# A graph layer's loop: the order of transposes and products on TensorE, and the banks of its prologue

## The chip, the cores and the metric

The kernel runs on one core of one Trainium2 chip. Times are microseconds of device time of that core, the median over runs of the whole program. A core has TensorE (PE), VectorE (DVE), ScalarE (ACT), GpSimd (POOL) and SyncE (SP, which here issues the DMAs). They run on their own, each in the order of its program, and wait for each other on semaphores.

## The reference

Two layers on a graph of 4096 nodes with 256 features. The change touches the first, a graph attention layer with four heads:

```python
h = inputs @ W                                       # 4096 x 256
hr = h.reshape(N, F_OUT, H)                          # 64 features, 4 heads
e = s_src[:, None, :] + s_dst[None, :, :]            # two dot products per node and head
e = jnp.where(e >= 0, e, ALPHA * e)                  # ALPHA = -0.2
att = jax.nn.softmax(e * adj[:, :, None], axis=1)
out = jnp.einsum('ijh,jfh->ihf', att, hr)
out = out.reshape(N, H * F_OUT) + bias + inputs @ res_w + res_b
x = layernorm(x + out)
```

The second layer (attention with top-p sparsification, two steps) comes after it, in two further stages of the kernel.

## The kernel before

The first stage ends near 1438 us in the profile. The work is cut into 128 **units** u: tile t = u // 4 of 128 nodes, and head h = u % 4. A unit's scores are a 128x4096 array in `ub[u % 3]`. Its way through the engines:

- ACT, `linear(u)` (L1013): the right 2560 columns of s_src + s_dst. DVE, `masked(u)`: the left 1536 columns (L1340), then over all 4096 the leaky step (L1342, needs `linear(u)`) and the product with the adjacency tile and row maximum (L1344), then the sign of the maximum (L1346). DVE takes up a buffer again when PE has turned unit u-3.
- ACT, `ex(u)` (L1019): the exponential with its sum, after `masked(u)`.
- PE, `turn(g)` (L806): transposes one chunk of 1024 columns, 8 matmuls, into one of three slots of two PSUM banks. A unit has NCH = 4 chunks; g = 4u + c. The first waits for `ex(u)`; each waits until the slot three back has been evacuated. g0 is 4u.
- ACT, `ev(g)` (L1026): evacuates that slot into `pt[g % PTR]`, PTR = 4.
- PE, `pv(g)` (L757): 8 products of that chunk with the features `h_s`, two matmul records each, accumulated over the unit in bank 6 or 7.

The evacuation waits, besides for its turn, for the buffer's last reader:

```python
ac.wait_ge(s_t, i + 1)
if gq >= PTR:
    ac.wait_ge(s_pv, gq - PTR + 1)
```

Once per tile come: on ACT `out_turned(t)` (L1060), which waits for all 16 `pv` of the tile and is issued in the next unit with u % 4 = 0 after two evacuations; on PE `turn_back(t)` (L765 to L770) in that unit and `turn_x` (L783); in the unit with u % 4 = 1 `rows` on PE (L796, L789), and on ACT `ev_y0` (L1052) and `ev_rows` (L1042, L1043); on DVE `post_a` (L1314 to L1324) and `post_b` (L1329) after the units with u % 4 = 2 and 3.

ACT's order in a unit is ex(u), ev_y0 and ev_rows where due, linear(u+2), four evacuations (with out_turned after the second where due), ev_x where due. PE's order is rows where due, pv(g0-2), pv(g0-1), four turns, turn_x where due, pv(g0), pv(g0+1), turn_back where due. So two of the four pv of a unit are done in the next.

Ahead of the loop is a prologue. PE computes 32 `features(t)` (L722), which ACT copies to `h_s` and `ssc` (L1001, L1002), interleaved with 16 `broadcast(i)` (L714), which ACT copies to `sd_s` (L997), pairs of features behind each broadcast from the fifth on, and the last seven (25 to 31) at the end. In between ACT issues linear(0) to linear(2) and ex(0), ex(1). When all features are computed, SP loads `u10`, for which PE's loop waits. A product of two weights, w1·w2 (L733), goes to bank 0 and is copied at L1067.

Of the kernel before, what the change touches and what calls it, by code (L numbers as in the profile page):

```python
# [10 lines left out]
ACT = mybir.ActivationFunctionType  # L11
# [15 lines left out]
def gat_topp_kernel(nc, xT, x, adj, adjTb, Wp, WT, aT, res_w, bias, res_b, ident, sel,  # L27
                    W1, W2T, W3T, U1T, U2T, ln_g, ln_b, out):
    N = adj.shape[0]
    NT = N // 128  # L30
    TBK = min(8, NT)
    NCH = NT // TBK
    CW = TBK * 128
    NL = N // 512
# [28 lines left out]
    with ctx:  # L63
# [18 lines left out]
        def bank(b, n=1):  # L82
            return ps[:, 512 * b:512 * (b + n)]

        def sem(name):
            return ctx.enter_context(nc.semaphore(name))
# [25 lines left out]
        ssc = cst.take(NT, 4)  # L112
# [10 lines left out]
        h_s = r0.take(NT, 256)  # L123
# [8 lines left out]
        mkq0 = r0.take(2, 128)  # L132
# [3 lines left out]
        xT_s = b0[:, HR + N:HR + 3 * N].rearrange("p (k n) -> p k n", k=2)  # L136
        p0 = Region(b0, r0.at - 1024)
        WA = p0.take(2, 264)
# [5 lines left out]
        w1s = p0.take(256)  # L144
        w2s = p0.take(64)
# [96 lines left out]
        s_mc = sem("s_mc")  # L242
# [11 lines left out]
        s_hc = sem("s_hc")  # L254
# [46 lines left out]
        i = 0  # L301
# [14 lines left out]
        def turned(u):  # L316
            return slot_of[u * NCH + NCH - 1] + 1
# [373 lines left out]
        def _(pe):  # L691
            mm = nc.tensor.matmul
            pe.wait_ge(s_c, 16 * 4)
            for h in range(4):
                for k in range(2):
                    o = bank(0)[:, k * 8 + 2 * h:k * 8 + 2 * h + 2]
                    last = mm(o, WTs[0:64, h, k * 128:(k + 1) * 128], aTs[0:64, 2 * h:2 * h + 2], start=True, stop=True)
            last.then_inc(s_wa, 1)
            pe.wait_ge(s_wab, 1)
            for c in range(NL):  # L700
# [3 lines left out]
                for k in range(2):  # L704
                    last = mm(bank(1 + c % 2)[0:40, :], WD[:, k, :], xT_s[:, k, c * 512:(c + 1) * 512],
                              start=(k == 0), stop=(k == 1))
# [9 lines left out]
                last.then_inc(s_sd, 1)  # L716

            def features(t):
                if t >= 3:
                    pe.wait_ge(s_hc, 2 * (t - 2))  # L720
                for k in range(2):
                    last = mm(bank(5 + t % 3)[:, 0:264], xT_s[:, k, t * 128:(t + 1) * 128], WA[:, k, :],  # L722
                              start=(k == 0), stop=(k == 1))
                last.then_inc(s_pm, 1)

            features(0)
            pe.wait_ge(s_lo, NL)
            pe.wait_ge(s_sel, 1)
# [1 line left out]
                broadcast(i)  # L730
            pe.wait_ge(s_w1, 16 * 2)
            for k in range(2):
                last = mm(bank(0)[:, (k + 1) * 64:(k + 2) * 64], w1s[0:64, k * 128:(k + 1) * 128], w2s[0:64, :],  # L733
                          start=True, stop=True)
            last.then_inc(s_m, 1)
            for i in range(NL // 2, 2 * NL):
                broadcast(i)
                for t in groups[i]:
                    features(t)
# [8 lines left out]
            def pv(gq):  # L748
                u, c = divmod(gq, NCH)
                t, h = divmod(u, 4)  # L750
                pe.wait_ge(s_ev, slot_of[gq] + 1)
                if h == 0 and c == 0 and t >= 2:
                    pe.wait_ge(s_po, t - 1)
                for b in range(TBK):
                    j = c * TBK + b
                    half = slice(64 * (b % 2), 64 * (b % 2) + 64)
                    last = mm(bank(6 + t % 2)[half, 128 * h:128 * h + 128], h_s[:, j, 64 * h:64 * h + 64],  # L757
                              pt[:, gq % PTR, b, :], start=(j < 2), stop=(j >= NT - 2))
                last.then_inc(s_pv, 1)

            def turn_back(t):
                pe.wait_ge(s_ot, t + 1)
                pe.wait_ge(s_xtl, 16 * (t + 1))
                y = bank(6 + t % 2)[:, 256:512]
                mm(y, ident_s, bb, start=True, stop=False)  # L765
                for k in range(2):
                    mm(y, xtl[:, k, :], RW[:, k, :], start=False, stop=(k == 1))
                for h in range(4):
                    for d in range(2):
                        last = mm(bank(6 + t % 2)[:, 64 * h:64 * h + 64], ots[:, 128 * h:128 * h + 128],  # L770
                                  ident_s[:, 64 * d:64 * d + 64], start=(d == 0), stop=(d == 1))
                last.then_inc(s_of, 1)

            def slot0(i):
                if i >= 3:
                    pe.wait_ge(s_ev, i - 2)
                return bank(2 * (i % 3), 2)

            def turn_x(t):
                pe.wait_ge(s_ya, t + 1)  # L780
                b = slot0(xslot[t])
                for k in range(2):
                    last = nc.tensor.transpose(b[:, k * 128:(k + 1) * 128], ys[:, t % 2, k * 128:(k + 1) * 128],  # L783
                                               ident_s)
                last.then_inc(s_t, 1)

            def keys(t, o):
                for k in range(2):
                    last = mm(o, mkq0[:, k, :], xts[:, k, :], start=(k == 0), stop=(k == 1))  # L789
                return last  # L790

            def rows(t):
                pe.wait_ge(s_ev, xslot[t] + 1)
                b = slot0(gslot[t])
                for k in range(2):
                    mm(b[:, 0:512], xts[:, k, :], u10[:, k, :], start=(k == 0), stop=(k == 1))  # L796
                keys(t, b[:, 512:640]).then_inc(s_t, 1)

            def turn(gq):
                u, c = divmod(gq, NCH)  # L800
                if c == 0:
                    pe.wait_ge(s_x, u + 1)
                o = slot0(slot_of[gq])
                for b in range(TBK):
                    j = c * TBK + b
                    last = nc.tensor.transpose(o[:, b * 128:(b + 1) * 128],  # L806
                                               ub[:, u % UB, j * 128:(j + 1) * 128], ident_s)
                last.then_inc(s_t, 1)

            pe.wait_ge(s_gu, 16 * 2)  # L810
            for u in range(NU):
                g0 = u * NCH
                if u % 4 == 1 and u >= 9:
                    rows((u - 9) // 4)
                if u >= 1:
                    pv(g0 - 2)
                    pv(g0 - 1)
                for c in range(NCH):
                    turn(g0 + c)
                if u % 4 == 0 and u >= 8:  # L820
                    turn_x((u - 8) // 4)
                pv(g0)
                pv(g0 + 1)
                if u >= 4 and u % 4 == 0:
                    turn_back(u // 4 - 1)
# [4 lines left out]
            for t in range(NGX, NT):  # L830
# [4 lines left out]
                last = keys(t, bank(6)[:, 128 * (t - NGX):128 * (t - NGX) + 128])  # L835
# [148 lines left out]
        def _(ac):  # L984
            act = nc.scalar.activation
# [6 lines left out]
            def broadcast_ev(i):  # L992
                h, c = divmod(i, NL // 2)
                ac.wait_ge(s_sd, i + 1)
                if i == 3 * NL // 2:
                    ac.wait_ge(s_bb, 1)
                act(sd_s[:, h, c * 1024:(c + 1) * 1024], bank(1 + 2 * (i % 2), 2), ACT.Copy).then_inc(s_sdc, 1)  # L997

            def features_ev(t):
                ac.wait_ge(s_pm, t + 1)  # L1000
                act(h_s[:, t, :], bank(5 + t % 3)[:, 0:256], ACT.Copy).then_inc(s_hc, 1)  # L1001
                act(ssc[:, t, :], bank(5 + t % 3)[:, 256:264].rearrange("p (h e) -> p h e", e=2)[:, :, 0],  # L1002
                    ACT.Copy).then_inc(s_hc, 1)

            def linear(u):
                t, h = divmod(u, 4)
                if u >= UB:
                    ac.wait_ge(s_t, turned(u - UB))
                if u <= 1:
                    ac.wait_ge(s_sdc, NL // 2 * (u + 1))  # L1010
                if u == 0:
                    ac.wait_ge(s_hc, 2)
                act(ub[:, u % UB, LSP:N], sd_s[:, h, LSP:N], ACT.Identity,  # L1013
                    bias=ssc[:, t, h:h + 1]).then_inc(s_e, 1)

            def ex(u):
                ac.wait_ge(s_u, u + 1)
                b = ub[:, u % UB, :]
                act(b, b, ACT.Exp, bias=nm[:, u % 4:u % 4 + 1], accum_out=zp[:, u % 16:u % 16 + 1]).then_inc(s_x, 1)  # L1019
# [44 lines left out]
                broadcast_ev(i)  # L1064
            linear(0)
            ac.wait_ge(s_m, 1)
            act(mkq0[:, :, 0:64], bank(0)[:, 64:192].rearrange("p (k n) -> p k n", k=2), ACT.Copy).then_inc(s_mc, 1)  # L1067
            for i in range(NL // 2, 2 * NL):
                broadcast_ev(i)
                if i == 2 * NL - 1:  # L1070
                    linear(2)
                for t in groups[i]:
                    features_ev(t)
                if i == NL - 1:
                    linear(1)
                if i == NL + 2:
                    ex(0)
            for t in groups[2 * NL]:
                features_ev(t)
                if t == NT - 4:  # L1080
                    ex(1)
            for u in range(NU):
                if u >= 2:
                    ex(u)
# [549 lines left out]
```

## Time and profile before

| | us |
|---|---|
| median of 3 runs | 3947.09 (3944.65 to 3949.58) |
| the profiled execution's own time | 3949.58 |
| its span | 3947.7 |
| PE busy | 3601.9 (91%) |
| DVE busy | 3572.2 (90%) |
| ACT busy | 3065.4 (78%) |

Busy times are over the whole span, with three stages in it. The rows below are of the first stage; a row of the timeline merges instructions of one line that follow each other.

### The profile page before, as it was taken

How to read it: one execution, taken by the hardware profiler on the slowest of the kernel's cores; microseconds unless marked ns; L12 is line 12 of the kernel's file. 1: busy time of each engine (PE TensorE's matmuls, PEld its weight loads, DVE VectorE, ACT ScalarE, POOL GpSimd, SP SyncE). 2: the span in 40 equal slices, each digit the busy share in tenths (PEclk: the TensorE clock that was granted, in tenths of full speed). 3: DMA queues.
4: the chain of work that ended last, by engine and by line, in shares of the span. 5: the costliest groups of instructions: out<-in, count | busy, mean ns of one | idle time of the engine just before them, and what ended most of it. 6: DMA issues, size and time to landing. Idle time of an engine off the chain costs nothing.

```text
span 3947.7 us, 66296 instructions
## 1 busy us (share of the span) xinstructions
PE 3601.9 (91%) x25368; PEld 3037.3 (77%) x25368; DVE 3572.2 (90%) x6240; ACT 3065.4 (78%) x3107; POOL 1337.5 (34%) x1508
## 2 busy tenths in 40 slices
PE   8888888888888859999999989999999999999993
PEld 5777777777777748787777768888887888888883
DVE  4999999999999969999999499999999899999994
ACT  6999999999999955555555378888888788888870
POOL 0000000000000001111111155555655569999996
PEclk9999999999999989999999999999999999999996
DMA  2112112112112140000000333333333433333331
GB/s 107 51 56 83 56 56 83 56 56 83 56 56 83 56 133 15 17 17 17 21 17 19 116 92 97 99 100 97 96 101 105 132 114 119 119 115 116 114 101 42
DMA packets 155870, 302.98 MB, mean 77 GB/s; under 512 B 16666, under 2 KB 117274, under 8 KB 151298
## 3 DMA queue, kind: packets, MB, share of 16 engines
q1 hardware_dynamic: 155522, 298.49, 23.6%
q8 instruction: 201, 3.29, 0.3%
q14 instruction: 147, 1.20, 0.1%
HBM read 256.67 MB, written 41.75 MB: 76 GB/s over the span
## 4 chain that ended last, share of the span: by engine, by line
DVE 50%; PE 21%; ACT 16%; POOL 7%; issue 4%; DMA 1%; DVEq 0%; SPq 0%; ACTq 0%; POOLq 0%; PEldq 0%; PEld 0%
DVE b L1344 12%; DVE b L1342 12%; PE ps L872 8%; PE ps L945 6%; DVE b L1395 4%; ACT b L1191 4%; ACT b L1192 4%; DVE b L1562 3%; DVE b L1340 3%; DVE b L1453 3%; DVE b L1451 3%; DVE b L1432 2%; POOL b L584 2%; ACT b L1172 2%; POOL b L581 2%
## 5 line engine op out<-in xcount | busy, mean ns | idle before, releaser
L872 PE MATMUL ps<-b 128*128 128x257 f32 x4096 | 911.6, 382 | 21.1 <-DMA b<-in_adjTb 11.9
L945 PE MATMUL ps<-b 128*128 128x257 f32 x4096 | 903.1, 380 | 0.0
L872 PEld LDWEIGHTS ps<-b 128*128 128x128 f32 x4096 | 776.8, 190 | 146.7 <-DMA b<-in_adjTb 13.2
L945 PEld LDWEIGHTS ps<-b 128*128 128x128 f32 x4096 | 772.0, 190 | 113.4 <-ACT b L1129 0.8
L806 PE MATMUL ps<-cb,b 128*128 128x128 f32 x4096 | 507.0, 280 | 199.6 <-ACT b L1019 161.2
L806 PEld LDWEIGHTS ps<-cb,b 128*128 128x128 f32 x4096 | 456.5, 144 | 248.7 <-ACT b L1019 184.1
L1342 DVE SCALAR_TENSOR_TENSOR b<-b 128x4096 f32<-128x4096 f32 x128 | 566.5, 4426 | 13.4 <-ACT b L1013 9.1
L1344 DVE CUSTOM_DVE_ANT_0 b<-b 128x4096 f32<-128x4096 f32 x128 | 566.4, 4425 | 4.4
L547 POOL TENSOR_TENSOR cb<-cb 128x1 f32<-128x1 f32 x32 | 39.4, 1232 | 1395.0 <-DVE cb L1324 1395.0
L1026 ACT ACTIVATE b<-ps 128x1024 f32<-128x1024 f32 x512 | 490.9, 1063 | 9.5 <-PE ps L806 9.4
L1019 ACT ACTIVATE b<-b 128x4096 f32<-128x4096 f32 x128 | 482.0, 3766 | 3.7 <-DVE b L1346 3.1
L757 PE MATMUL ps<-b 128*64 128x128 f32 x8192 | 482.3, 275 | 0.0
L757 PEld LDWEIGHTS ps<-b 128*64 128x64 f32 x8192 | 443.9, 137 | 24.9 <-ACT b L1026 10.8
L1432 DVE SCALAR_TENSOR_TENSOR b<-b 128x4096 f32<-128x4096 f32 x99 | 445.8, 4503 | 3.5
L1191 ACT ACTIVATE b<-b 128x4096 fp8e4<-128x4096 f32 x93 | 345.0, 3709 | 7.9 <-ACT b L1143 5.7
L1192 ACT ACTIVATE b<-b 128x4096 fp8e4<-128x4096 f32 x93 | 344.9, 3709 | 3.0
L1562 DVE SCALAR_TENSOR_TENSOR b<-b 128x4096 f32<-128x4096 f32 x64 | 287.5, 4492 | 42.9 <-issue 30.9
L1013 ACT ACTIVATE b<-b 128x2560 f32<-128x2560 f32 x128 | 315.3, 2464 | 3.6
L1259 ACT ACTIVATE b<-ps 128x1024 f32<-128x1024 f32 x256 | 242.1, 1031 | 59.4 <-PE ps L931 59.3
L931 PE MATMUL ps<-cb,b 128*128 128x128 f32 x2048 | 242.3, 278 | 44.0 <-DVE b L1562 42.5
L931 PEld LDWEIGHTS ps<-cb,b 128*128 128x128 f32 x2048 | 231.8, 143 | 55.4 <-DVE b L1562 51.1
L1172 ACT ACTIVATE b<-b 128x4096 f32<-128x4096 f32 x64 | 237.0, 3704 | 25.1 <-DVE b L1381 19.9
(194 smaller groups left out, 4899.1 us busy)
## 6 DMA issues: line engine op xcount, KB each, us to landing
b<-in_adjTb SPq DMA_DIRECT2D x256, 512.0 KB, 3.8
b<-in_adj SPq DMA_DIRECT2D x32, 2048.0 KB, 8.5
h_d<-b SPq DMA_DIRECT2D x64, 128.0 KB, 1.8
b<-h_d SPq DMA_DIRECT2D x64, 128.0 KB, 2.6
b<-in_xT SPq DMA_DIRECT2D x4, 1024.0 KB, 9.7
b<-in_xT SPq DMA_DIRECT2D x32, 128.0 KB, 8.3
gx_d<-b SPq DMA_DIRECT2D x32, 128.0 KB, 1.8
X_d<-b SPq DMA_DIRECT2D x32, 128.0 KB, 8.3
```

Of the source, the lines that this page charges most:

```text
L757: last = mm(bank(6 + t % 2)[half, 128 * h:128 * h + 128], h_s[:, j, 64 * h:64 * h + 64], pt[:, gq % PTR, b, :], start=(j < 2), stop=(j >= ...
L806: last = nc.tensor.transpose(o[:, b * 128:(b + 1) * 128], ub[:, u % UB, j * 128:(j + 1) * 128], ident_s)
L872: last = mm(b[:, 0:XA], aj[:, q % AJR, e, :], xf[:, j, :], start=(j == 0), stop=(j == NT - 1))
L931: last = nc.tensor.transpose(o[:, b * 128:(b + 1) * 128], scores(s, t)[:, j * 128:(j + 1) * 128], ident_s)
L945: last = mm(o[:, 0:XA], at[:, q % ATR, b, :], xa[:, j, :], start=(j == 0), stop=(j == NT - 1))
L1019: act(b, b, ACT.Exp, bias=nm[:, u % 4:u % 4 + 1], accum_out=zp[:, u % 16:u % 16 + 1]).then_inc(s_x, 1)
L1026: act(pt[:, gq % PTR].rearrange("p a b -> p (a b)"), bank(2 * (i % 3), 2)[:, 0:CW], ACT.Copy).then_inc(s_ev, 1)
L1191: alink(act(junk, e, ACT.Sign, bias=neg, accum_out=C, saturate=False))
L1192: alink(act(junk, e, ACT.Relu, bias=neg, accum_out=S, saturate=False))
L1342: link(v.scalar_tensor_tensor(out=b, in0=b, scalar=SLOPE, in1=b, op0=ALU.mult, op1=ALU.max))
L1344: link(v.tensor_tensor_reduce(out=b, in0=b, in1=adj_s[t % 2], scale=1.0, scalar=-3.0e38, op0=ALU.mult, op1=ALU.max, accum_out=nm[:, u % 4: ...
L1432: link(v.scalar_tensor_tensor(out=VN, in0=E, scalar=mid, in1=E, op0=ALU.is_gt, op1=ALU.mult, accum_out=G))
```

## The change

In the loop PE's order becomes three turns, pv(g0-2), the fourth turn, pv(g0-1). In the prologue the features rotate through two banks (5, 6) instead of three (5, 6, 7), w1·w2 goes to bank 7, and on ACT ex(1) moves from behind feature 28 to behind the last pair of features (23, 24), with linear(2) right behind it instead of ahead of that pair.

```diff
             def features(t):
-                if t >= 3:
-                    pe.wait_ge(s_hc, 2 * (t - 2))
+                if t >= 2:
+                    pe.wait_ge(s_hc, 2 * (t - 1))
                 for k in range(2):
-                    last = mm(bank(5 + t % 3)[:, 0:264], xT_s[:, k, t * 128:(t + 1) * 128], WA[:, k, :],
+                    last = mm(bank(5 + t % 2)[:, 0:264], xT_s[:, k, t * 128:(t + 1) * 128], WA[:, k, :],
...
             for k in range(2):
-                last = mm(bank(0)[:, (k + 1) * 64:(k + 2) * 64], w1s[0:64, k * 128:(k + 1) * 128], w2s[0:64, :],
+                last = mm(bank(7)[:, k * 64:(k + 1) * 64], w1s[0:64, k * 128:(k + 1) * 128], w2s[0:64, :],
...
                     rows((u - 9) // 4)
+                for c in range(3):
+                    turn(g0 + c)
                 if u >= 1:
                     pv(g0 - 2)
+                turn(g0 + 3)
+                if u >= 1:
                     pv(g0 - 1)
-                for c in range(NCH):
-                    turn(g0 + c)
                 if u % 4 == 0 and u >= 8:
                     turn_x((u - 8) // 4)
                 pv(g0)
...
             def features_ev(t):
                 ac.wait_ge(s_pm, t + 1)
-                act(h_s[:, t, :], bank(5 + t % 3)[:, 0:256], ACT.Copy).then_inc(s_hc, 1)
+                act(h_s[:, t, :], bank(5 + t % 2)[:, 0:256], ACT.Copy).then_inc(s_hc, 1)
...
             for i in range(NL // 2, 2 * NL):
                 broadcast_ev(i)
-                if i == 2 * NL - 1:
-                    linear(2)
                 for t in groups[i]:
                     features_ev(t)
                 if i == NL - 1:
                     linear(1)
                 if i == NL + 2:
                     ex(0)
+                if i == 2 * NL - 1:
+                    ex(1)
+                    linear(2)
             for t in groups[2 * NL]:
                 features_ev(t)
-                if t == NT - 4:
-                    ex(1)
```

The other copies out of the moved banks follow them (L1002, L1067).

## Rows read from the trace of the kernel before

**Rows 1.** The page's first part: busy us (share of the span) and instructions, by engine.

```profile
PE 3601.9 (91%) x25368; PEld 3037.3 (77%) x25368; DVE 3572.2 (90%) x6240; ACT 3065.4 (78%) x3107; POOL 1337.5 (34%) x1508
```

**Rows 2.** Waits from 120 to 1380 us: us in total, times, longest us.

```profile
PE ps L806 <- ACT b L1019: 151.5, 89, 2.1
...
ACT b L1042 <- PE ps L789: 42.8, 29, 1.8
...
ACT b L1019 <- DVE b L1346: 2.7, 10, 0.3
...
ACT b L1026 <- PE ps L806: 0.8, 2, 0.5
```

**Rows 3.** Timeline of DVE: start us, us, engine line op, and the idle time before.

```profile
799.86 1.01 DVE L1340 TENSOR_SCALAR b<-b 128x1536 f32<-128x1536 f32 x1
...
832.27 1.01 DVE L1340 TENSOR_SCALAR b<-b 128x1536 f32<-128x1536 f32 x1
...
842.31 1.01 DVE L1340 TENSOR_SCALAR b<-b 128x1536 f32<-128x1536 f32 x1
```

**Rows 4.** Timeline of ACT, one tile's four units.

```profile
800.77 3.84 ACT L1019 ACTIVATE b<-b 128x4096 f32<-128x4096 f32 x1
...
826.51 2.47 ACT L1013 ACTIVATE b<-b 128x2560 f32<-128x2560 f32 x1
828.84 3.80 ACT L1026 ACTIVATE b<-ps 128x1024 f32<-128x1024 f32 x4
832.45 3.79 ACT L1019 ACTIVATE b<-b 128x4096 f32<-128x4096 f32 x1
...
836.14 2.51 ACT L1013 ACTIVATE b<-b 128x2560 f32<-128x2560 f32 x1
...
842.81 3.84 ACT L1019 ACTIVATE b<-b 128x4096 f32<-128x4096 f32 x1
...
848.40 0.60 ACT L1042 ACTIVATE b<-ps 128x512 f32<-128x512 f32 x1 [1.39 <-PE ps L789]
...
849.29 2.44 ACT L1013 ACTIVATE b<-b 128x2560 f32<-128x2560 f32 x1
```

**Rows 5.** Timeline of PE in the unit with u % 4 = 0 and behind it.

```profile
836.38 2.84 PE L806 MATMUL ps<-cb,b 128*128 128x128 f32 x24 [1.69 <-ACT b L1019]
839.61 1.09 PE L806 MATMUL ps<-cb,b 128*128 128x128 f32 x8 [0.39 <-ACT b L1026]
...
840.96 1.97 PE L757 MATMUL ps<-b 128*64 128x128 f32 x32
842.86 0.70 PE L765 MATMUL ps<-b,cb 128*128 128x256 f32 x2
...
848.30 1.97 PE L757 MATMUL ps<-b 128*64 128x128 f32 x32
```

**Rows 6.** Timeline of ACT and PE at the end of the stage.

```profile
1407.16 3.73 ACT L1019 ACTIVATE b<-b 128x4096 f32<-128x4096 f32 x1
...
1411.03 3.71 PE L806 MATMUL ps<-cb,b 128*128 128x128 f32 x32 [1.56 <-ACT b L1019]
1412.16 3.78 ACT L1026 ACTIVATE b<-ps 128x1024 f32<-128x1024 f32 x4 [1.18 <-PE ps L806]
...
1427.50 0.44 PE L783 MATMUL ps<-cb,b 128*128 128x128 f32 x2
```

**Rows 7.** Timeline of PE: four of its longest pauses before transposes in this stage.

```profile
326.76 2.84 PE L806 MATMUL ps<-cb,b 128*128 128x128 f32 x24 [2.07 <-ACT b L1019]
...
369.22 5.38 PE L806 MATMUL ps<-cb,b 128*128 128x128 f32 x32 [2.09 <-ACT b L1019]
...
666.41 2.84 PE L806 MATMUL ps<-cb,b 128*128 128x128 f32 x24 [1.94 <-ACT b L1019]
...
1435.83 0.69 PE L783 MATMUL ps<-cb,b 128*128 128x128 f32 x2 [3.14 <-DVE b L1329]
```

**Rows 8.** Busy us (instructions) of each engine in one stretch, with PE's granted clock.

```profile
1434.00:1436.00 2.00, 0.17 (x1) 0.17 (x2) 1.04 (x4) 0.00 (x0) 0.55 (x1) 0.57 0.00 0
```

**Rows 9.** Timeline of ACT, PE and SP at the start of the loop.

```profile
60.06 1.16 PE L722 MATMUL ps<-b 128*128 128x264 f32 x4 [1.09 <-ACT b L1002]
...
68.10 2.42 ACT L1013 ACTIVATE b<-b 128x2560 f32<-128x2560 f32 x1
...
70.91 5.61 PE L722 MATMUL ps<-b 128*128 128x264 f32 x24 [0.90 <-ACT b L1002]
...
76.55 0.90 SPq L337 DMA_DIRECT2D b<-in_U1T  x2
...
80.61 6.33 PE L806 MATMUL ps<-cb,b 128*128 128x128 f32 x32 [4.09 <-DMA b<-in_U1T]
...
95.27 3.74 ACT L1019 ACTIVATE b<-b 128x4096 f32<-128x4096 f32 x1
```

More of the change, by code:

```diff
@@ L1000, in features_ev @@
                 ac.wait_ge(s_pm, t + 1)
-                act(h_s[:, t, :], bank(5 + t % 3)[:, 0:256], ACT.Copy).then_inc(s_hc, 1)
-                act(ssc[:, t, :], bank(5 + t % 3)[:, 256:264].rearrange("p (h e) -> p h e", e=2)[:, :, 0],
+                act(h_s[:, t, :], bank(5 + t % 2)[:, 0:256], ACT.Copy).then_inc(s_hc, 1)
+                act(ssc[:, t, :], bank(5 + t % 2)[:, 256:264].rearrange("p (h e) -> p h e", e=2)[:, :, 0],
                     ACT.Copy).then_inc(s_hc, 1)
@@ L1066, in _ @@
             ac.wait_ge(s_m, 1)
-            act(mkq0[:, :, 0:64], bank(0)[:, 64:192].rearrange("p (k n) -> p k n", k=2), ACT.Copy).then_inc(s_mc, 1)
+            act(mkq0[:, :, 0:64], bank(7)[:, 0:128].rearrange("p (k n) -> p k n", k=2), ACT.Copy).then_inc(s_mc, 1)
             for i in range(NL // 2, 2 * NL):
                 broadcast_ev(i)
-                if i == 2 * NL - 1:
-                    linear(2)
                 for t in groups[i]:
```

## The prediction

> **What bounds the kernel now.** The page comes first: DVE and PE are both busy for about nine tenths of the span, ACT for less [rows 1]. That average covers three stages, so the second reading is the waits of the stage that the change touches, 120 to 1380 us [rows 2]. DVE has no row of its own there: it waits for nothing worth listing. ACT waits for DVE ten times, 2.7 us in all, and 29 times for TensorE at the rows of g·x, 42.8 us. PE has the long pauses, 151.5 us of them before the transposes of L806, each ended by an exponential (L1019). The third reading gives the cycle of four units (one tile t, four heads): DVE starts L1340 at 799.86 and again at 842.31, so 42.45 us [rows 3]; the same exponential of ACT starts at 800.77 and 842.81, 42.04 us, of which 1.4 are a wait for PE [rows 4]. So DVE sets the pace, and ACT, which is busy nearly without a gap, has 42.45 - 42.04 = 0.4 us of slack per cycle. That is the number of this case: whatever makes ACT wait more than 0.4 us per cycle makes ACT the bound. PE has slack in time but not in order, and its order is what is changed.
>
> **The unit as it is now.** Take a plain unit (u mod 4 = 2 or 3) and count from the start of linear(u+2) on ACT, which is where ex(u) has ended. ACT: linear 2.33 us, four evacuations in 3.61 (0.90 each), then the next exponential with its accumulator, together 836.14 - 826.51 = 9.63 [rows 4]. PE: it has done pv(g0-2) and pv(g0-1) before ex(u) ended; it starts turn 0 at +0.24, three turns take 0.93 each, turn 3 waits for the first evacuation until +3.47, and two pv take 1.90, 0.95 each [rows 5]. From the start of a turn until ACT starts on its result 1.13 us pass [rows 6]. Turn 3 from +3.47 gives 4.60, and ACT wants it at 2.33 + 2.71 = 5.04: ACT never waits.
>
> **The change in the steady loop, step by step.** No instruction of the loop is added or removed; PE's order becomes turn 0, 1, 2, pv(g0-2), turn 3, pv(g0-1). What counts is who waits for pv(g0-1). PTR is 4 and a unit has four chunks, so the evacuation of chunk 3 writes the pt buffer that pv(g0-1) reads, and L1025 makes it wait for exactly that pv; out_turned waits for it too (L1055).
> Plain unit: turns to +3.03, pv(g0-2) to 3.98, turn 3 to 4.91 (the first evacuation has long freed its banks), pv(g0-1) starts at 4.95 or so and reaches ACT 1.13 later, at 6.08. ACT wanted to start at 5.04: it waits 1.04 us. Queued behind it on ACT are ex(u+1) and linear(u+3); with ex(u+1) waits PE's next turn, with linear DVE's second operation. So the unit takes 9.63 + 1.04 = 10.67 us against 842.31 - 832.27 = 10.04 on DVE: ACT is the bound [rows 3]. Two such units per cycle: +2.1.
> Unit u mod 4 = 0: out_turned is issued after two evacuations, at 2.33 + 1.80 = 4.13, and now waits until 6.08: +1.95.
> Unit u mod 4 = 1: ACT reaches its rows at 6.67 + 1.95 + 3.96 = 12.58, counted from the linear before, and PE is ready with them at 6.22 (after the transpose of L783) + 1.90 (two pv) + 5.44 (turn_back and rows, 848.30 - 842.86) = 13.56, seen by ACT at 13.66 [rows 4, 5]. The wait is 1.08 where it was 1.39, and linear starts at 14.55 where it was 849.29 - 836.14 = 13.15. Then turn 3 waits for the first evacuation until 18.02, and pv(g0-1) behind it reaches ACT at 20.12, where 19.59 was wanted: +0.53. Both units together: 1.40 + 0.53 = +1.93.
> ACT's cycle is then 42.04 + 1.93 + 2.08 = 46.05 us, 3.6 over DVE's.
>
> **The clock.** In a plain unit PE now goes from pv(g0-1) through pv(g0) and pv(g0+1), 2.8 us, and then waits for ACT's last evacuation, ex and the next turn, which start 1.13, 0.90 and 3.93 us after one another from the start of pv(g0-1): 5.96. Its pause is 5.96 - 2.83 = 3.13 us where it was 1.69, three times a cycle (before the units 2, 3 and 0; in unit 1 the rows stand right ahead of the turns). What does a pause do? All pauses of this stage under 2 us, some 80, are followed by transposes at full clock (24 in 2.84); of the nine with 2.07 to 2.10, six are followed by 32 transposes in 5.38 us, against 3.71 at full clock; the one of 3.14 near the stage's end is followed by transposes at half clock [rows 5 to 8]. So a pause of 3.13 drops the clock in between six of nine cases and all of them; I take five in six, the middle. Its price: 5.38 - 3.71 = 1.67 us, all of it in the chain turns - pv - ev3. The upper bound is the first unit, 32 transposes in 6.33 us after an idle stretch of 4.09: 2.62 [rows 9]. Below, zero. The sum takes 3 x 5/6 x 1.67 = +4.2 us: 50.25 per cycle.
> The Trainium skill (TensorE: Matmul & The Clock Gate, section "Why this matters for your kernels") wants no long idle stretch of TensorE between bursts of matmuls, because it brings the engine back to half rate. The row of 3.14 agrees; taken as a rule for every one of the pauses it would give 3 x 1.67 = 5.0 and a cycle of 51.05, 25 us more over the stage.
>
> **The start.** Before, ACT went from linear(2) at 68.10 through six features to ex(1), and PE filled its three banks with the last three features under it, so its last feature ended at 76.5, where SP issues the load of u10 [rows 9]. Now ACT has two features (0.7), ex(1) (3.7) and linear(2) (2.4) ahead of feature 25: 74.9. PE has computed 25 and 26 by then; the other five take 0.9 each (24 records, six features, in 5.61) from about 75.5 on: 80.0. The load, and the first turn behind it, come 3.5 later. At linear(1) and ex(0), where PE now runs on while ACT is away (it waited 1.09 at 60.06), it has a bank less in hand, one feature of 0.9 each time: +1.7. The edit of the bank of w1·w2 costs nothing: the same two products at the same place in PE's order, and nothing waits for bank 7 there. ex(2), now at 95.27 [rows 9], comes about 5.4 later. Bounds: 0 to 8.
> **The end.** The last two units have no linear to cover the wait: ev3 starts 5.77 after the turns instead of 3.8, +1.4 net of what DVE gave away there, and PE has six pv behind the last turns instead of four, 2 x 0.95 = 1.9: +3.3 [rows 6].
>
> **The sum.** From ex(2) at 95.27 to ex(126) at 1407.16 there are 31 cycles, 1311.9 us [rows 6, 9]. After: 31 x 50.25 = 1557.8, less 2.0 because the first has no rows: 1555.8, so +243.9. With start and end +252.6. The two stages behind start later and are otherwise the same instructions. The profiled execution took 3949.6 with a span of 3947.7; its own time + 252.6 = 4202, and the median of the runs lies 2.5 lower: 4200.
>
> **The rivals.**
> *The clock holds* (22%): pauses of 3.13 do nothing. For it: three of the nine pauses of 2.07 to 2.10 were followed by full clock [rows 7]. Against it: the only one as long. 31 x 46.05 - 2 - 1311.9 = +113.7, with start and end +122: 4070.
> *Every pause at the long price* (12%): the half clock lasts until the pv are done. For it: the first unit's turns, which stayed slow for 6 us. Cycle 46.05 + 3 x 2.62 = 53.9, +357 for the stage, 4311.
> *DVE stays the bound* (6%), the case that ends on the other side: one mechanism, ev3 not held by pv(g0-1). It decides at 0.4 us of ACT waiting per cycle. If PE were through with pv(g0-1) before 5.04, the new order would only bring the turns of unit 1 forward by the 1.9 us of the two pv that stood between rows and turns, which ACT, with its evacuations due at 2.33 behind linear, has no use for. DVE's 42.45 stay, and of start and end only the 3.5 of the late load are sure: 3951, within 0.2%; faster by more would take 8 us that no row offers. For it: ACT L1026 waits for PE now 0.8 us in all, two times [rows 2]. Against it: it does so because the pv are done before ex ends, and L1025 with a ring of four chunks.
> The forecast has 60%.
>
> **Numbers.** Range 4060 to 4290: it takes in nearly all of the case in which the clock holds and the forecast's own range, 4130 to 4270 (pauses from two in three at 1.67, less a slow stretch that begins inside the pause, to all of them at about 2.3). A measurement of this kernel tells 0.2%, 8 us, from no change. Faster 0.02, same 0.02, slower 0.96.
>
> **What the profile after will show.** ACT L1026 waits for PE L757, about 1.0 us or more in two units of four and 0.5 in a third, some 90 waits where none is listed now; ACT L1060 waits for L757, 1.9 us; PE L806 waits for L1019 about 3.1 us each; DVE L1342 waits for ACT L1013 in the steady loop; the cycle between two L1340 of the same head is 46 (clock holds) to 54. Transposes in groups of 24 with 2.84 us tell a held clock, above 4 a fallen one. If DVE's cycle is still 42.45, the reading of the ring is wrong. If the cycle is 46 the clock price was wrong; if over 54, PE itself, slow, has become the bound.

## The result and the profile after

| | before | after |
|---|---|---|
| median of the runs, us | 3948.31 (3944.65 to 3949.58) | 4187.79 (4183.75 to 4192.62) |
| span of the profiled execution, us | 3947.7 | 4188.8 |
| DVE busy, share of the span | 90% | 85% |
| end of the first stage (ACT's copy to `kr` behind it), us | 1438.27 | 1678.75 |

The changed kernel is slower: ratio 1.0609, 95% interval 1.059 to 1.0627, +239.5 us. The two stages behind take the same time as before (4188.8 - 1678.75 = 2510.1 against 3947.7 - 1438.27 = 2509.4), so all of it is in the first stage, +240.5 us.

The page's first part, busy us by engine. The instructions are as many as before on every engine (compare [rows 1]). Of PE's 111 us more, 110 are in the first stage, most of them transposes at half clock (50 groups with 1.90 us more each, see below).

```profile
PE 3713.3 (89%) x25368; PEld 3118.6 (74%) x25368; DVE 3575.3 (85%) x6240; ACT 3082.3 (74%) x3107; POOL 1337.3 (32%) x1508
```

The waits of the stage, 120 to 1640 us (us in total, times, longest). Against [rows 2], where ACT waited for DVE ten times and for L757 never, ACT now waits for L757 143 times, 220 us in all (L1062 is out_turned, L1028 the evacuation), and DVE waits for linear (L1015) 92 times. The pauses of PE before the turns are nearly as many and nearly twice as long (3.1 us each where they were 1.7).

```profile
PE ps L806 <- ACT b L1021: 286.0, 92, 3.4
DVE b L1343 <- ACT b L1015: 126.1, 92, 3.6
ACT b L1062 <- PE ps L757: 111.0, 31, 4.1
ACT b L1028 <- PE ps L757: 109.0, 112, 2.1
...
ACT b L1044 <- PE ps L789: 31.1, 30, 1.0
```

ACT's timeline over plain units and the unit with u % 4 = 0, the counterpart of [rows 4]. From linear to linear 850.57, 861.35 and 872.14: 10.79 us per unit, with the wait of 1.01 before the fourth evacuation in each. In the unit from 872.14 on the wait of out_turned is 3.54, and not the 1.87 that it is at full clock in a run below: PE's turns ahead of it ran slow.

```profile
850.57 2.42 ACT L1015 ACTIVATE b<-b 128x2560 f32<-128x2560 f32 x1
852.90 2.83 ACT L1028 ACTIVATE b<-ps 128x1024 f32<-128x1024 f32 x3
856.74 1.02 ACT L1028 ACTIVATE b<-ps 128x1024 f32<-128x1024 f32 x1 [1.01 <-PE ps L757]
...
861.35 2.43 ACT L1015 ACTIVATE b<-b 128x2560 f32<-128x2560 f32 x1
...
867.52 1.02 ACT L1028 ACTIVATE b<-ps 128x1024 f32<-128x1024 f32 x1 [1.01 <-PE ps L757]
...
872.14 2.42 ACT L1015 ACTIVATE b<-b 128x2560 f32<-128x2560 f32 x1
...
879.92 0.60 ACT L1062 ACTIVATE b<-ps 128x512 f32<-128x512 f32 x1 [3.54 <-PE ps L757]
...
887.61 0.60 ACT L1044 ACTIVATE b<-ps 128x512 f32<-128x512 f32 x1 [1.04 <-PE ps L789]
```

PE's timeline of the same units (compare [rows 5]). Three turns, one pv, the fourth turn without a wait for the evacuation, then three pv; pv(g0-1) starts at 855.54 and the evacuation of chunk 3 1.20 us later, at 856.74. The pause is 3.12 where it was 1.69. The second group of 24 transposes took 2.84, the third 4.51.

```profile
850.72 2.84 PE L806 MATMUL ps<-cb,b 128*128 128x128 f32 x24 [3.12 <-ACT b L1021]
853.49 1.09 PE L757 MATMUL ps<-b 128*64 128x128 f32 x16
854.51 1.09 PE L806 MATMUL ps<-cb,b 128*128 128x128 f32 x8
855.54 2.84 PE L757 MATMUL ps<-b 128*64 128x128 f32 x48
861.50 2.84 PE L806 MATMUL ps<-cb,b 128*128 128x128 f32 x24 [3.12 <-ACT b L1021]
...
872.29 4.51 PE L806 MATMUL ps<-cb,b 128*128 128x128 f32 x24 [3.12 <-ACT b L1021]
```

The granted clock (third column from the end, ahead of the DMA share and GB/s) in the stretches of 2 us over that third group:

```profile
872.00:874.00 2.00, 1.71 (x12) 1.71 (x13) 1.85 (x4) 2.00 (x3) 0.00 (x0) 0.80 0.04 8
874.00:876.00 2.00, 2.00 (x11) 2.00 (x10) 1.34 (x1) 2.00 (x3) 0.00 (x0) 0.50 0.00 0
876.00:878.00 2.00, 2.00 (x23) 1.57 (x22) 2.00 (x1) 0.38 (x1) 0.00 (x0) 0.85 0.00 0
```

The start and the end of the stage (compare [rows 9, 6]). PE waited 5.09 us for ACT's copy of feature 25, computed the last five features in 7.39 us, and began its turns at 87.46; ex(2) starts at 101.58 instead of 95.27. ex(126) starts at 1642.40 instead of 1407.16.

```profile
75.85 7.39 PE L722 MATMUL ps<-b 128*128 128x264 f32 x20 [5.09 <-ACT b L1004]
...
87.46 5.35 PE L806 MATMUL ps<-cb,b 128*128 128x128 f32 x32 [4.22 <-DMA b<-in_U1T]
...
101.58 3.70 ACT L1021 ACTIVATE b<-b 128x4096 f32<-128x4096 f32 x1
...
1642.40 3.70 ACT L1021 ACTIVATE b<-b 128x4096 f32<-128x4096 f32 x1
...
1657.03 4.26 PE L806 MATMUL ps<-cb,b 128*128 128x128 f32 x24 [3.12 <-ACT b L1021]
```

So the stage's 240.5 us, but for a rounding of 0.1, are 6.3 before ex(2), 1540.8 - 1311.9 = 228.9 over the 31 cycles, and 5.2 behind ex(126). The mean cycle is 1540.8 / 31 = 49.70 us.

### The profile page after: what moved, and what is told of

Its sections match the earlier page's. It is cut to its first block, busy times and chain, and to the rows that moved or that the text cites. A ratio compares the mean times of both kernels' runs of the same rounds, so it can differ in the third digit from the quotient of the medians.

```text
span 4188.8 us, 66296 instructions
## 1 busy us (share of the span) xinstructions
PE 3713.3 (89%) x25368; PEld 3118.6 (74%) x25368; DVE 3575.3 (85%) x6240; ACT 3082.3 (74%) x3107; POOL 1337.3 (32%) x1508
## 4 chain that ended last, share of the span: by engine, by line
PE 41%; ACT 24%; DVE 22%; POOL 7%; issue 5%; DMA 1%; DVEq 0%; SPq 0%; ACTq 0%; POOLq 0%; PEldq 0%; PEld 0%
PE ps L806 13%; ACT b L1021 9%; PE ps L874 7%; PE ps L757 7%; PE ps L947 5%; DVE b L1396 4%; ACT b L1192 4%; ACT b L1193 4%; DVE b L1563 3%; ACT b L1028 3%; DVE b L1454 3%; DVE b L1452 3%; DVE b L1433 2%; POOL b L584 2%; ACT b L1173 2%
## 5 line engine op out<-in xcount | busy, mean ns | idle before, releaser
L806 PE MATMUL ps<-cb,b 128*128 128x128 f32 x4096 | 599.3, 309 | 322.9 <-ACT b L1021 298.5
L806 PEld LDWEIGHTS ps<-cb,b 128*128 128x128 f32 x4096 | 535.2, 160 | 370.2 <-ACT b L1021 321.5
L1028 ACT ACTIVATE b<-ps 128x1024 f32<-128x1024 f32 x512 | 499.2, 1021 | 136.3 <-PE ps L757 117.9
L757 PE MATMUL ps<-b 128*64 128x128 f32 x8192 | 516.8, 278 | 0.0
L757 PEld LDWEIGHTS ps<-b 128*64 128x64 f32 x8192 | 448.0, 139 | 54.8 <-issue 40.9
L1015 ACT ACTIVATE b<-b 128x2560 f32<-128x2560 f32 x128 | 310.6, 2427 | 3.6
L1260 ACT ACTIVATE b<-ps 128x1024 f32<-128x1024 f32 x256 | 242.2, 1031 | 59.2 <-PE ps L933 59.1
L933 PE MATMUL ps<-cb,b 128*128 128x128 f32 x2048 | 242.6, 278 | 43.9 <-DVE b L1563 42.5
L933 PEld LDWEIGHTS ps<-cb,b 128*128 128x128 f32 x2048 | 232.1, 143 | 55.2 <-DVE b L1563 50.8
```

The costliest lines, as they stand in the source:

```text
L806: last = nc.tensor.transpose(o[:, b * 128:(b + 1) * 128], ub[:, u % UB, j * 128:(j + 1) * 128], ident_s)
L933: last = nc.tensor.transpose(o[:, b * 128:(b + 1) * 128], scores(s, t)[:, j * 128:(j + 1) * 128], ident_s)
L1028: act(pt[:, gq % PTR].rearrange("p a b -> p (a b)"), bank(2 * (i % 3), 2)[:, 0:CW], ACT.Copy).then_inc(s_ev, 1)
```

## The experiments

Unless said otherwise "before" is the kernel before, run on the same chip beside each (median 3947.9 to 3948.4).

**The loop's order alone.** The changed loop with the prologue of before.

```diff
-                if u >= 1:
-                    pv(g0 - 2)
-                    pv(g0 - 1)
-                for c in range(NCH):
-                    turn(g0 + c)
+                for c in range(3):
+                    turn(g0 + c)
+                if u >= 1:
+                    pv(g0 - 2)
+                turn(g0 + 3)
+                if u >= 1:
+                    pv(g0 - 1)
```

> Only the order of the loop is changed; the prologue is that of before. Theory (evacuation of chunk 3 and out_turned wait for pv(g0-1), and the longer pause lowers TensorE's clock): all but the start of the loss is here. The changed kernel's ex(2) starts 6.3 us later than before's, so 4188 - 6 = 4182, and the cycle stays 49.7 us. Rival (two banks for the features and the moved exponential leave ACT and DVE out of step for the whole stage): well under 4180, nearer to 3950.

Measured 4178.57, ratio 1.0581 (1.0565 to 1.0597), +230.5. The loop's order is 96% of the loss. The rival of a prologue that leaves the loop out of step is out. The rest, 9 us, is more than the 6 expected; the next run has it too.

**The prologue alone.** The changed kernel with the loop of before (the diff above, reversed).

> Only the prologue is changed; the loop's order is that of before. Theory: DVE's L1342 of unit 3 starts 5.9 us later and the loop behind it runs at DVE's pace as before, so 3948 + 6 = 3954. Rival 1 (the lateness is made up within the loop): 3948. Rival 2 (the loop stays out of step): over 4000.

Measured 3957.07, ratio 1.0024 (1.0015 to 1.0033), +9.0; the stage ends 9.7 us later. 230.5 + 9.0 = 239.5, the whole difference: the two parts of the change add up.

**Only two banks.** Before, with the features in two banks; ACT's order as it was.

```diff
-                if t >= 3:
-                    pe.wait_ge(s_hc, 2 * (t - 2))
+                if t >= 2:
+                    pe.wait_ge(s_hc, 2 * (t - 1))
...
-                    last = mm(bank(5 + t % 3)[:, 0:264], xT_s[:, k, t * 128:(t + 1) * 128], WA[:, k, :],
+                    last = mm(bank(5 + t % 2)[:, 0:264], xT_s[:, k, t * 128:(t + 1) * 128], WA[:, k, :],
...
```

> The kernel before with the features in two banks instead of three; the order of ACT, the bank of w1 w2 and the loop are those of before. It splits the start's loss of 9 us, measured with the whole new prologue. Theory: with ex(1) where it was, PE loses one feature's time at linear(1), ex(0) and ex(1), 0.9 us each: 3948 + 2.7 = 3951. Rival (the banks are all of the start's loss): 3957.

Measured 3954.55, ratio 1.0018 (1.0009 to 1.0027), +6.2, by the trace's stage end +5.1. It lies between theory and rival: the banks are about two thirds of the start's loss of 9.0, and the rest comes with the moved exponential (which no run moves alone).

**Filling the pause.** The changed kernel with matmuls that nothing uses, behind pv(g0+1) in three units of four.

```diff
+                if u % 4 != 0 and u < NU - 1:
+                    o = slot0(slot_of[g0 + NCH])
+                    for b in range(16):
+                        mm(o[:, (b % 8) * 128:(b % 8 + 1) * 128], ident_s, h_s[:, b, 0:128], start=True, stop=True)
```

> The changed kernel with 16 more matmuls on TensorE behind pv(g0+1) in the units with u % 4 not 0, written into the slot that the next turn overwrites; nothing waits for them. They take 1.9 us of the pause of 3.1. Theory: the pause of 1.2 us leaves the clock at full speed, the cycle is the 46.5 us of an undisturbed one (24.92 + 2 x 10.79 in the changed kernel's trace), 3.2 less than the mean of 49.7: 4188 - 31 x 3.2 = about 4088. Rival (the slow transposes cost nothing, as the ring's wait hides them, or the clock falls for another reason than the pause): 4188; a second rival (the extra matmuls delay the next turns): above 4188.

Measured 4127.9, ratio 1.0453 (1.0437 to 1.0469). More work on PE, and 60 us faster than the changed kernel: the rival that the clock costs nothing is out. But it isn't the 100 expected, and the profile says why, in PE's timeline: the added matmuls (L831) are two records each and take 3.7 us, more than the pause, so the turns start behind them and late; each plain unit is 11.2 us where it was 10.8.

```profile
874.46 2.84 PE L757 MATMUL ps<-b 128*64 128x128 f32 x48
877.23 3.84 PE L831 MATMUL ps<-b,cb 128*128 128x128 f32 x32
880.90 2.78 PE L806 MATMUL ps<-cb,b 128*128 128x128 f32 x24
```

**Filling it with half as many.** `range(8)` in place of `range(16)`.

> The run with extra matmuls again, with 8 instead of 16. Sixteen took 3.7 us, twice what was reckoned (two records each), more than the pause of 3.1, and pushed the turns of three units per cycle back by 0.4 us. Eight take 1.85, so the pause is 1.3. Theory: clock at full speed, no turn delayed, cycle 46.5: 4188 - 31 x 3.2 = 4088. Rival (the clock's fall costs less than the records say, and the first filler run's gain was all there is): 4128.

Measured 4092.85, ratio 1.0365 (1.0349 to 1.0381), 95 us under the changed kernel. In PE's and ACT's timelines the pause is 1.14 or 1.15, each group of 24 transposes takes 2.84, out_turned (L1066) waits 1.87 and the evacuation (L1032) 1.01. The cycle from 837.10 to 883.59 is 46.49, and the granted clock of the window from 120 to 1380 us is 1.00, where the changed kernel has 0.93. All 94 pauses of this kind are followed by 24 transposes in 2.84 us.

```profile
861.08 2.05 PE L831 MATMUL ps<-b,cb 128*128 128x128 f32 x16
864.28 2.84 PE L806 MATMUL ps<-cb,b 128*128 128x128 f32 x24 [1.15 <-ACT b L1025]
```

The window from 120 to 1380 us, with the granted clock third from the end, of this run and then of the changed kernel:

```profile
120.00:1380.00 1260.00, 1147.59 (x12559) 1019.42 (x12560) 1134.72 (x788) 1110.87 (x893) 33.91 (x27) 1.00 0.16 57
```

```profile
120.00:1380.00 1260.00, 1004.78 (x10566) 887.73 (x10566) 1064.10 (x732) 1040.71 (x835) 31.37 (x25) 0.93 0.15 53
```

```profile
837.10 3.73 ACT L1025 ACTIVATE b<-b 128x4096 f32<-128x4096 f32 x1
...
870.30 1.02 ACT L1032 ACTIVATE b<-ps 128x1024 f32<-128x1024 f32 x1 [1.01 <-PE ps L757]
...
881.03 0.60 ACT L1066 ACTIVATE b<-ps 128x512 f32<-128x512 f32 x1 [1.87 <-PE ps L757]
...
883.59 3.73 ACT L1025 ACTIVATE b<-b 128x4096 f32<-128x4096 f32 x1
```

This run splits the loss. The mean cycle of before, over the same 31 cycles, is 1311.9 / 31 = 42.3 us, and that of this run 46.5. So 3.2 us of the changed kernel's 49.70 are the clock, and 46.5 - 42.3 = 4.2 are ACT's waits for the two moved pv.

**Five pt buffers.** The changed kernel with a ring of five. The products of rows are of other numbers here: u10 is read from sd_s, and its load goes to the fifth buffer and isn't used.

```diff
-    PTR = 4
+    PTR = 5
...
-        u10 = r0.take(2, 512)
+        u10 = sd_s[:, 0, 0:1024].rearrange("p (a b) -> p a b", b=512)
+        u10d = pt[:, 4].rearrange("p a b -> p (a b)").rearrange("p (a b) -> p a b", b=512)
...
```

> The changed kernel with five pt buffers instead of four, so that the evacuation of chunk 3 waits for pv(g0-2) and no longer for pv(g0-1). To make room, u10 is read from other data (the first 1024 columns of sd_s), its load goes to the fifth buffer and is not used: the products of rows are of other numbers. Theory: plain units go back to 9.63 us on ACT, out_turned still waits 1.95, so ACT's cycle is 43.5 with a full clock; the pause is 2.2 to 2.5, which lowers the clock in up to half of the cases at 1.7 us each, 2.5 per cycle: between 3990 and 4065, 4020 as a middle. Rival (the ring is not what ev waits for): 4188.

Measured 4045.09, ratio 1.0239 (1.0223 to 1.0254), within the expected stretch: 143 of the 239 us are gone, with PE's order untouched. L1029 (the evacuation) has no wait for L758 (pv) left in the list; what stays is out_turned's wait (L1063) and the turns themselves where they are slow. Not all of the 143 us are the evacuation's waits: the pauses are shorter too, 2.0 and 2.6 us, and the slow groups of transposes are 27 with 43 us more in all, where the changed kernel has 51 with 96. By these rows some 54 us of the gain are the clock's, an estimate.

```profile
ACT b L1063 <- PE ps L758: 67.6, 29, 3.3
...
ACT b L1029 <- PE ps L807: 21.4, 29, 1.4
```

**The same ring in the kernel before.** The same diff on before, as a control, with the same other numbers in rows.

> Control: the kernel before with five pt buffers and the same replacement of u10 by other data as in the run with five buffers under the new order. Theory: before, ev never waits for pv, so nothing changes: 3948, within 4. Rival (the replacement itself moves the time): another number, which would then be taken off the other run.

Measured 3949.62, ratio 1.0001 (0.9991 to 1.0011). Neither the fifth buffer nor the replacement moves before.

**The new order in some units only.** Three kernels with before's prologue and the new order where `new` holds.

```diff
+                new = u % 4 >= 2
-                if u >= 1:
+                if u >= 1 and not new:
                     pv(g0 - 2)
                     pv(g0 - 1)
-                for c in range(NCH):
+                for c in range(3):
                     turn(g0 + c)
+                if u >= 1 and new:
+                    pv(g0 - 2)
+                turn(g0 + 3)
+                if u >= 1 and new:
+                    pv(g0 - 1)
```

> The kernel before with the new order of PE only in the units with u % 4 = 2 and 3. Theory: ACT's unit grows by 1.04 to 1.15 twice, 42.04 + 2.2 = 44.3 per cycle at full clock; the pauses before the units 3 and 0 are 3.13 and that before unit 2 stays 1.56, so about two thirds of the clock's 3.2 come too: 46.4, less 42.4, times 31: +124, 4072. At full clock it would be 4006. Rival (each unit alone is hidden by ACT's slack of 0.4): 3948.

Measured 4076.05, ratio 1.0319 (1.0302 to 1.0336), +128.1, as the theory had it.

With `u % 4 == 0`:

> The kernel before with the new order only in the units with u % 4 = 0. Theory: out_turned waits 1.95 more, the wait of ev_rows shrinks by 0.55, so ACT's cycle is 42.04 + 1.40 = 43.4, 1.0 over DVE's; pv(g0-2) and pv(g0-1) of the other units stay ahead of the exponential, so the pauses stay at 1.7 but the one before unit 0, where two pv are moved out: 1.7 + 1.9 = 3.6, which lowers the clock often, one third of the clock's 3.2: between 3980 at full clock and 4015; 4010. Rival (the wait for rows takes it all up): 3948 to 3955.

Measured 4048.28, ratio 1.0254 (1.0236 to 1.0271), +100.4, where 62 were expected and 67 was the upper end. The mechanism holds (L1066 waits 98.4 us, 29 times), the price doesn't. The pause before this unit is 3.43 us, and in the trace 30 of the 31 groups of transposes behind it are slow, by 1.97 on the average; "one third of the clock's 3.2" assumed that each pause costs alike.

```profile
887.99 5.38 PE L806 MATMUL ps<-cb,b 128*128 128x128 f32 x24 [3.43 <-ACT b L1025]
```

With `u % 4 == 1`:

> The kernel before with the new order only in the units with u % 4 = 1. Theory: the turns start 1.9 us earlier, which ACT cannot use, and ev of chunk 3 waits for pv(g0-1), +0.5, about ACT's slack of 0.4 per cycle; no pause grows before this unit, as rows stand ahead of its turns. 3948 to 3955, 3950. Rival (the earlier turns help): under 3944.

Measured 3954.99, ratio 1.0019 (1.0009 to 1.0029), +7.1, at the upper end of the expected. In ACT's timeline the cycle is 887.84 - 845.19 = 42.65 us, against ACT's 42.04 of [rows 4] and DVE's 42.45 of [rows 3]: the evacuation starts 0.6 late, 0.4 of it is ACT's slack, and the 0.2 left is what 31 cycles make 7 us of.

```profile
845.19 3.83 ACT L1025 ACTIVATE b<-b 128x4096 f32<-128x4096 f32 x1
...
857.26 1.03 ACT L1032 ACTIVATE b<-ps 128x1024 f32<-128x1024 f32 x1 [0.45 <-PE ps L757]
...
887.84 3.81 ACT L1025 ACTIVATE b<-b 128x4096 f32<-128x4096 f32 x1
```

The three together give 128.1 + 100.4 + 7.1 = 235.6 for the 230.5 of the loop alone. That they nearly add up is in part luck, as two things cancel. Each part has the slack of 0.4 us to itself, which makes the sum 2 x 0.4 x 31 = 25 us smaller; and the parts have 62 slow groups of transposes with 125 us more, where the whole has 50 with 95, which makes it 30 larger.

**A way to gain.** Two kernels from before try what the reading of it offers: ACT's wait for its rows, 1.4 us per cycle, is slack that could be turned into a better split of the scores. turn_back and rows are moved ahead of pv(g0) and pv(g0+1) in the unit with u % 4 = 0.

```diff
-                if u % 4 == 1 and u >= 9:
-                    rows((u - 9) // 4)
...
-                pv(g0)
-                pv(g0 + 1)
                 if u >= 4 and u % 4 == 0:
                     turn_back(u // 4 - 1)
+                if u % 4 == 0 and 8 <= u < NU - 1:
+                    rows((u + 1 - 9) // 4)
+                pv(g0)
+                pv(g0 + 1)
```

> The kernel before with turn_back and rows ahead of pv(g0) and pv(g0+1) in the unit with u % 4 = 0. Theory: ACT finds its rows ready and loses the wait of 1.4 us per cycle, so its slack over DVE grows from 0.4 to 1.8; DVE sets the pace, so the time stays: 3948 within 4. Rival (ACT's wait is on the path): 3948 - 31 x 1.4 = 3905. Rival 2 (the order of PE is as brittle here as it was for the two pv): over 3960.

Measured 3950.68, ratio 1.0005 (0.9996 to 1.0014): no change, as it should be while DVE sets the pace. But the slack did not grow to 1.8 either. The wait for the rows is gone from the list, and the evacuation now waits for its turn, 34.3 us in all against the 42.8 of [rows 2]: the wait has moved. And 13 groups of transposes behind pauses of 2.2 and 2.4 us are slow, 22 us in all, at no cost that the time shows.

```profile
ACT b L1026 <- PE ps L806: 34.3, 34, 1.4
```

With `LSP = 3 * N // 8 - 256` besides:

> The same with the border between DVE's and ACT's part of the scores moved from column 1536 to 1280 (LSP). L1340 takes 1.01 us for 1536 columns, linear 2.33 for 2560: DVE's cycle loses 4 x 0.17 = 0.7, ACT's gains 4 x 0.23 = 0.9 on 40.65. Theory: DVE 41.77, ACT 41.6, so 3948 - 31 x 0.68 = 3927. Rival (ACT without slack passes each delay on to DVE): 3948 or more.

Measured 3943.83, ratio 0.9989 (0.998 to 0.9998), 4.6 us faster, not 21. ACT's and DVE's timelines show both reasons. The four pv now stand between the rows and the next unit's turns, and the first evacuation there waits 0.79 us for a turn; and L1340 went from 1.01 to 0.88 us, not to 0.84. ACT's cycle is 883.62 - 841.28 = 42.34, so ACT is now the bound, and DVE waits for linear, 0.45 us in this cycle.

```profile
841.28 3.85 ACT L1019 ACTIVATE b<-b 128x4096 f32<-128x4096 f32 x1
...
849.71 3.78 ACT L1026 ACTIVATE b<-ps 128x1024 f32<-128x1024 f32 x4 [0.79 <-PE ps L806]
...
883.62 3.85 ACT L1019 ACTIVATE b<-b 128x4096 f32<-128x4096 f32 x1
```

```profile
858.48 0.88 DVE L1340 TENSOR_SCALAR b<-b 128x1280 f32<-128x1280 f32 x1
859.81 4.42 DVE L1342 SCALAR_TENSOR_TENSOR b<-b 128x4096 f32<-128x4096 f32 x1 [0.45 <-ACT b L1013]
```

It beats before by 0.1%. That is less than the 0.2% by which runs of this kernel differ, and no more than a sign. What a further move of the border would give wasn't tried.

## Why the prediction came out, point by point

- **DVE is the bound, with 0.4 us of slack on ACT.** Right. DVE's cycle in before is 42.44 to 42.47 us from the second cycle on; the 42.04 that were read off ACT are a cycle in which it catches up, and ACT's others go up to 42.93, with DVE's pace as their mean. The new order in unit 1 alone puts the number to the test: 0.6 us more on ACT lengthen the cycle by 0.2. Each edit that adds more than that costs more.
- **The evacuation of chunk 3 waits for pv(g0-1).** Right, and shown by the ring of five, where these waits are gone; in the run with the filled pause, at full clock, the 1.01 us stay. Predicted unit 10.67, measured 10.79. The listed wait of 1.01 doesn't compare with the predicted 1.04: it begins where the third evacuation ends, 0.12 behind the start that the fourth would have had, so the fourth starts 1.13 late. The difference comes from the changes between transposes and products: 8 transposes after products, or the reverse, start the next group 1.02 or 1.03 us later, where before's rows gave 0.95 and 0.93 within a long group, and the last pv reaches ACT after 1.20, not 1.13. Together these are 0.24 us; the first turn came 0.09 earlier than forecast (0.15 behind linear), and 0.04 had been allowed for. A reordered chain had been priced with the rates of unbroken groups. The evacuation has 112 waits where some 90 were forecast: behind slow turns that of chunk 2 waits too.
- **out_turned waits 1.95, ev_rows' wait shrinks to 1.08, unit 1 has 0.53.** The listed waits are 1.87, 1.04 and 0.45 at full clock, and they too begin a little behind the start that was due. The full-clock cycle was predicted as 46.05 and is 46.49 in the run with the filled pause, for the reason just given: the term was too small by 0.4, 14 us over the stage.
- **The pause.** Predicted 3.13, measured 3.12 and 3.13.
- **How often it lowers the clock, and for how much.** Here the prediction failed: this term was mis-sized in both factors. Five in six was taken; of the 94 pauses of 3.12 and 3.13 in the changed loop 50 were followed by slow transposes, 53%. The price was taken as 1.67; the mean is 1.90 (rows of 4.2 to 4.5 and of 5.38 for the 24 that take 2.84). 3 x 0.53 x 1.90 = 3.0, and the cycles differ by 49.70 - 46.49 = 3.2, where 4.2 was summed: -31 us over the stage. The two errors go against each other: the share was too high and the price too low.
- **The start.** Predicted +5.4 at ex(2), in bounds of 0 to 8; measured +6.3 there in the changed kernel, and 9.0 over the whole time with the prologue alone, outside the bounds. What failed is the price of the last five features: they were given 0.9 each, and took 7.39 us, because PE had waited 5.09 for ACT and came back slow (ACT's copies of them start 1.76, 1.72, 0.89 and 0.89 us apart); with the prologue alone it is 7.71 behind 5.10. The start also differs by some microseconds between executions: the first turn begins at 80.61 in before and at 78.18 in the run with the same prologue and the new loop, at 87.46 and 91.22 in the two with the new prologue. So 6.3 and 9.0 are two readings of one term.
- **The end.** Predicted +3.3, measured +5.2: the last group of turns is a slow one (4.26).
- **The sum.** 252.6 forecast, 240.5 measured in the stage: cycle 243.9 against 228.9 (+14 from the waits, -31 from the clock, and +2 because the forecast took off the first cycle's missing rows, which the mean of 49.70 has in it), start and end 8.7 against 11.5. Errors of opposite sign make the total look better than its parts; that much of it is luck.
- **The rivals.** "The clock holds" would have given 4070; the filled pause, which is that case by experiment, gives 4092.85. (The sum under "every pause at the long price" comes to 4313, not 4311.) "Every pause at the long price" is out with 53%. "DVE stays the bound" is out with 143 waits of ACT for L757.

## What to carry to other kernels

Before moving work on an engine that has idle time, ask which ring buffer or semaphore counts that work: here TensorE was idle 15% of the stage, and two products moved behind three transposes became what the next engine's evacuation waits for, because the ring held exactly one unit (143 waits, 220 us). Compare the new wait with the slack between the two busiest engines (0.4 us per cycle of 42), not with idle shares. And look at what a reordering does to the length of an engine's pauses: two fifths of this loss (95 of 239 us) came from TensorE coming back from longer pauses at half clock, and eight useless matmuls in the pause, in three units of four, gave them back.

## What the hardware showed that was not expected

A pause of the same length lowers the clock in some cases and not in others, and longer is not simply worse: counting groups of turns that took over 0.3 us more than at full clock, none of 85 behind pauses under 2.0 us in the kernel before; 20 of 65 behind 2.0 us and 6 of 30 behind 2.6 us with the ring of five; 12 of 16 behind 2.4 us with the rows early; 50 of 94 behind 3.1 us in the changed kernel, but 11 of 31 behind 3.1 us and 18 of 30 behind 3.3 us with the new order in plain units only; 30 of 31 behind 3.4 us with it in the units with u % 4 = 0 only. In the changed kernel the slow groups come in a pattern that repeats over some cycles. What decides within one length was not separated here.

The Trainium skill (TensorE: Matmul & The Clock Gate, section "Why this matters for your kernels") warns of idle gaps between bursts as what halves the clock; the trace agrees in the direction, and the run with the filled pause shows the remedy, but with 50 of 94 the rule taken for every pause, 25 us more than the forecast's sum, would have been further off.
